# One chunk's bias a head added on TensorE in full fp32 instead of multiplied in by POOL

## The chip, the cores and the metric

The kernel runs on the 8 NeuronCores of one Trainium2 chip. The cores exchange nothing: core c computes 512 of the 4096 tokens, half of one sequence, and needs the keys and values of the whole sequence of 1024. The metric is the device time of one execution, in microseconds, of the slowest core. One profiled execution shows one core, the slowest, unless another is named.

## The reference

The input x is (4, 1024, 128). The block is attention with a relative position bias, then a mixture of experts, each with a layer norm before it and a residual around it.

```
qkv = layernorm(x) @ w_qkv + b_qkv                     # 16 heads of 8
h = relu(rel[..., None] * w1[0] + b1)                  # rel = sign(i-j) * log1p(|i-j|), 32 hidden
bias = transpose(h @ w2 + b2)                          # one value per head and distance
attn = softmax(q @ k.T / sqrt(8) + bias)
x = x + (attn @ v) @ w_out + b_out
g = sigmoid(two largest router logits), divided by their sum
x = x + sum over 8 experts of g_e * ((silu(xt @ w_gate) * (xt @ w_up)) @ w_down)
```

The bias of a head depends on the distance of query and key alone, so for each core and head it is one row of 1536 numbers.

## The kernel before

Keys lie on partitions, queries along the free axis. A head's 1024 keys are 8 chunks of 128; for each chunk the scores are a tile of 128 keys by 512 queries. q and k are split into three bf16 parts each and stacked on 72 rows, so that one bf16 matmul gives a product of nearly fp32 accuracy.

The softmax needs each query's maximum of score plus bias. For it TensorE computes every head's scores once more with queries on partitions (`score_max`, L864, two matmuls of 512 columns for each of 4 query tiles), and DVE adds the bias and takes the maximum in one instruction (`take_max`, L646). POOL splits the maxima of a head into two bf16 numbers (`split_maxima`, L391 and L393), TensorE transposes these (`transpose_shift`, L904), and ACT copies them under the query operand (`copy_shift`, L498), as two more rows of it. The scores of the next head (`score_exp`, L882) then come out with the maximum subtracted. This is done one head ahead: the maxima of head u+1 are split on POOL behind chunk 2 of head u (`SPLIT_AT`) and transposed on TensorE at chunk 6 (`SHIFT_AT`).

ACT takes the exponential of each chunk's scores from PSUM into one of 13 buffers `prob` (L521). The bias comes in as a factor. The bias row of a head is loaded as a table `tab` of 128 partitions by 1408 columns, in which partition p starts p numbers later (`load_tab`); ACT makes its exponential `etab` in two halves (L494), and the 512 columns from k * 128 on are the factor of chunk k. The multiplication prob *= etab is done by POOL (L402) or DVE (L672). Which of them takes a chunk stands in a string for each head, one letter a chunk: M is POOL, D is DVE. Head 0 has `FIRST_BY`, head 15 has `LAST_BY`, and the 14 heads between have `BIAS_BY`, with five M and three D. At last `values_product` (L896) multiplies the chunk by the values, which carry a column of ones for the sum: four fp32 matmuls, one for each query tile, side by side in four column groups of the array.

Each engine has one queue and works it off in order. On TensorE the loop goes over groups of four chunks: the four scores with the `score_max` steps between them, then the value products of the four chunks that lie six back (`LAG`). The scores of the exponentials and the transposes of the shifts take turns in two PSUM banks (`exp_ps`, `wait_bank`): a score waits until ACT has read the one two turns before. SP issues the loads in one loop over heads: the table of head h+2, the four loads of the operands of head h+3, then for some heads 512 KB of expert weights. All these share one DMA queue.

After head 15 comes the output projection, the second layer norm, the router and the experts, on TensorE mainly: gate and up projections at L1002 to L1004, down projection at L1015.

TensorE shows an fp32 matmul as two records in the trace (L896: 512 matmuls, 1024 records), a bf16 one as one.

Of the kernel before, what the change touches and what calls it, by code (L numbers as in the profile page):

```python
# [18 lines left out]
HEADS, DH = 16, 8  # L19
RPE = 32  # L20
EXPERTS, HID = 8, 256
P = 128
QUERIES = BATCH * SEQ // CORES
QT = QUERIES // P
KC = SEQ // P
# [3 lines left out]
KROWS = SHIFT_AT_ROW + 2  # L29
# [29 lines left out]


FIRST_BY = "MMMDDDMM"
BIAS_BY = "MDMMDMDM"
LAST_BY = "MMDDDDMD"


def pattern(h):

    return FIRST_BY if h == 0 else LAST_BY if h == HEADS - 1 else BIAS_BY


def by(g):

    return pattern(g // KC)[g % KC]


def done_before(kind, g):

    return sum(by(i) == kind for i in range(g))
# [15 lines left out]
def turn_of(g):  # L94

    return g + 1 + min(HEADS - 1, (g - SHIFT_AT - 1) // KC + 1)
# [7 lines left out]
def build(nc, x_keys, x_queries, rpe_pack, w_pack, row_pack, w_last, w_gate, w_up, w_down, out):  # L104
    q_planes = nc.dram_tensor("q_planes", [HEADS * DH, PLANES, QUERIES], BF16).ap()
    k_planes = nc.dram_tensor("k_planes", [HEADS * DH, PLANES, SEQ], BF16).ap()
    bias_rows = nc.dram_tensor("bias_rows", [HEADS, NREL], FP32).ap()

    with ExitStack() as ctx:
        def sb(name, shape, dt=FP32):  # L110
            return ctx.enter_context(nc.sbuf_tensor(name, shape, dt))

        def sem(name):
            return ctx.enter_context(nc.semaphore(name))
# [16 lines left out]
        ident = sb("ident", [P, P])  # L131
# [18 lines left out]
        rest = [sb(f"rest{i}", [P, 512]) for i in range(3)]  # L150
# [6 lines left out]
        qst = [sb(f"qst{i}", [P, QUERIES], BF16) for i in range(4)]  # L157
        kst = [sb(f"kst{i}", [P, SEQ], BF16) for i in range(4)]
# [4 lines left out]
        shifts = sb("shifts", [P, QT, 2], BF16)  # L163
        ot_sb = [sb(f"ot_sb{i}", [P, P]) for i in range(2)]
        rden = [sb(f"rden{i}", [P, QT]) for i in range(2)]
        oall = xn[0]

        o_t = xt[0]
# [28 lines left out]
        exp_ps = [ps[:, 4 + i, :] for i in range(2)]  # L197
# [31 lines left out]
        planes_stored = sem("planes_stored")  # L229
        qk_loaded = [sem(f"qk_loaded{i}") for i in range(4)]  # L230
        tab_loaded = [sem(f"tab_loaded{i}") for i in range(2)]
        max_scores, max_done = sem("max_scores"), sem("max_done")
        shifts_high, shifts_ready, shift_in_ps, shift_copied = (sem("shifts_high"), sem("shifts_ready"),
                                                                sem("shift_in_ps"), sem("shift_copied"))
        exp_scores, exp_done = sem("exp_scores"), sem("exp_done")
# [28 lines left out]
        def load_head(sp, h):  # L264

            buf = h % 4
            if h < 4:
                sp.wait_ge(cleared, h + 1)
            q, k = q_planes[h * DH, 0, :], k_planes[h * DH, 0, :]
            for r in range(PLANES):  # L270
                rows_of = slice(r * PLANES * DH, (r + 1) * PLANES * DH)
                sp.dma_start(qst[buf][rows_of, :], bass.AP(q.tensor, q.offset + r * QUERIES,
                                                           [[PLANES * QUERIES, DH], [0, PLANES], [1, QUERIES]]))\
                  .then_inc(qk_loaded[buf], 16)
            sp.dma_start(kst[buf][0:ROWS, :], bass.AP(k.tensor, k.offset, [[0, PLANES], [SEQ, PLANES * DH], [1, SEQ]]))\
              .then_inc(qk_loaded[buf], 16)
# [7 lines left out]
        def load_tab(sp, h):  # L284
            row = bias_rows[h, 0:TABW]
            sp.dma_start(tab[h % 2][:, :], bass.AP(row.tensor, row.offset, [[1, P], [1, TABW]]))\
              .then_inc(tab_loaded[h % 2], 16)

        def load_weights(sp, i, part):

            half = slice(part * EXPERTS // 2 * HID, (part + 1) * EXPERTS // 2 * HID)
            sp.dma_start(w_raw[i][:, half], (w_gate, w_up, w_down)[i][:, half]).then_inc(w_loaded[i], 16)

        with nc.Block() as block:
            @block.sync
            def _(sp):
                def load_keys(i):
                    sp.dma_start(xk[:, 4 * i:4 * i + 4, :], x_keys[:, 4 * i:4 * i + 4, :])\
                      .then_inc(x_loaded[KEYS[i]], 16)

                load_keys(0)
                sp.dma_start(xq[:, :, :], x_queries).then_inc(x_loaded[QS], 16)
                load_keys(1)
                sp.dma_start(w_all[:, :], w_pack).then_inc(small_loaded, 16)
                sp.dma_start(rows[:, :], row_pack.partition_broadcast(P)).then_inc(rows_loaded, 16)

                sp.wait_ge(bias_ready, 1)
                sp.dma_start(bias_rows.rearrange("h (j c) -> (h j) c", j=RQ), bias[:, :]).then_inc(bias_stored, 16)
                sp.wait_ge(bias_stored, 16)
                load_tab(sp, 0)  # L310
                load_tab(sp, 1)

                for n in range(PLANES):
                    sp.wait_ge(plane_ready[QS][n], 1)
                sp.dma_start(q_planes, qp[:, :, :]).then_inc(planes_stored, 16)
                for i in KEYS:
                    for n in range(PLANES):
                        sp.wait_ge(plane_ready[i][n], 1)
                sp.dma_start(k_planes, kp[:, :, :]).then_inc(planes_stored, 16)
                sp.wait_ge(planes_stored, 2 * 16)  # L320
                load_head(sp, 2)
                for h in range(HEADS):
                    if h + 2 < HEADS:

                        sp.wait_ge(max_done, (h + 1) * QT)
                        sp.wait_ge(etab_made, 2 * (h + 1))
                        load_tab(sp, h + 2)
                    if h + 3 < HEADS:

                        if h >= 1:  # L330
                            sp.wait_ge(exp_scores, h * KC)
                        load_head(sp, h + 3)
                    if h in WEIGHTS_LOADED:
                        load_weights(sp, *WEIGHTS_LOADED[h])
                    if h == TAIL_LOADED:
                        sp.dma_start(w_tail[:, :, :], w_last).then_inc(tail_loaded, 16)
                for q in range(0, QT, 2):
                    sp.wait_ge(added, (EXPERTS - 1) * QT + q + 2)
                    sp.dma_start(out[:, q:q + 2, :], y[:, q:q + 2, :])\
                      .then_inc(stored, 16)  # L340
                sp.wait_ge(stored, QT // 2 * 16)
# [449 lines left out]
            def _(pe):  # L791
# [80 lines left out]
                def wait_bank(turn):  # L872

                    if turn >= 2:
                        pe.wait_ge(*users[turn - 2])

                def score_exp(g):
                    u, k = g // KC, g % KC
                    if k == 0:
                        pe.wait_ge(shift_copied, u + 1)  # L880
                    wait_bank(turn_of(g))
                    nc.tensor.matmul(exp_ps[turn_of(g) % 2], kst[u % 4][0:KROWS, k * P:(k + 1) * P],  # L882
                                     qst[u % 4][0:KROWS, :], start=True, stop=True).then_inc(exp_scores, 1)

                def values_product(g):
                    u, k = g // KC, g % KC
                    if by(g) == "M":
                        pe.wait_ge(pool_multiplied, done_before("M", g + 1))
                    else:
                        pe.wait_ge(dve_multiplied, done_before("D", g + 1))  # L890
                    if g == 0:
                        pe.wait_ge(v_ready, 2)
                    if k == 0 and u >= 2:
                        pe.wait_ge(norm_done, u - 1)
                    for j in range(QT):
                        last = nc.tensor.matmul(ot_ps[u % 2][VW * j:VW * j + VW, :], vall[:, k, u, :],  # L896
                                                prob[g % PROBS][:, j * P:(j + 1) * P], start=k == 0, stop=k == KC - 1)
                    last.then_inc(pv_done, 1)
# [43 lines left out]
                for base in range(0, STEPS + GROUP, GROUP):  # L942
                    for g in range(base, base + GROUP):
                        u, k = g // KC, g % KC
# [11 lines left out]
                for g in range(STEPS + GROUP - LAG, STEPS):  # L956
                    values_product(g)
# [5 lines left out]
                for q in range(QT):  # L963
                    last = nc.tensor.matmul(tail_ps[q // 2][:, q % 2, :], ot_sb[(HEADS - 1) % 2][:, :], w_tail[:, q, :],
                                            start=True, stop=True)
                last.then_inc(tail_in_ps, 1)
                keep_busy(IDLE2, idle2_ps)
                for q in range(QT):
                    pe.wait_ge(yn_ready, q + 1)
                    last = nc.tensor.transpose(yt_ps[q // 2][:, q % 2 * P:(q % 2 + 1) * P], yn[:, q, :], ident[:, :])  # L970
# [122 lines left out]
```

## Time and profile before

| | us |
|---|---|
| median of 3 runs | 229.58 (229.25 to 229.66) |
| the profiled execution | 230.79 |
| its span on the slowest core (core 7) | 229.0 |
| spans of the other cores | 220.8 to 227.6 |
| TensorE busy | 195.3 (85%) |
| DVE busy | 178.2 (78%) |
| POOL busy | 150.8 (66%) |
| ACT busy | 130.7 (57%) |

The span goes from a core's first instruction to its last. PE is TensorE, PEld its weight loads, which overlap with matmuls; DVE is VectorE, ACT ScalarE, POOL GpSimd, SP the queue that issues the loads. Attention takes the span from about 34 to 168 us, the experts the time from 180 us on. The granted clock is given as a share of TensorE's full clock of 2.4 GHz; 0.50 is 1.2 GHz. Records of single instructions overlap a little at their ends, since the end of a pipelined instruction is later than the start of the next: the distance of two starts tells what one costs in a stream, and its own length what the first to wait for it sees.

### The profile page before, as it was taken

To read this page: it belongs to the slowest core of one execution; us is meant where nothing else is said; L and a number is where in the kernel's file an instruction comes from. 1 tells how busy PE (TensorE), PEld (TensorE's weight loads), DVE (VectorE), ACT (ScalarE), POOL (GpSimd) and SP (SyncE) were. 2 spreads that over 40 slices of the span, in tenths; PEclk is the share of its full clock that TensorE was granted. 3 is DMA by queue.
4 is the path that set the end of the run, shared out by engine and by line. 5 is a ranking of instruction groups with operands and counts; after the bars stand their busy time and mean duration, and the time that the engine had idled before them with its cause. 6 is when DMAs were issued, how large, how long until landed. Compare 5 with 4: busy or idle time off the path is not lost.

```text
span 229.0 us, 4830 instructions; the slowest of 8 cores (220.8 to 229.0 us)
## 1 busy us (share of the span) xinstructions
PE 195.3 (85%) x1730; PEld 117.2 (51%) x1730; DVE 178.2 (78%) x369; ACT 130.7 (57%) x239; POOL 150.8 (66%) x166
## 2 busy tenths in 40 slices
PE   6478888999978879977997997797876799999994
PEld 6233542345433434533544443353466487998993
DVE  6863598979998877989599698959935447678775
ACT  2123556769969768987798798878540122322320
POOL 8532205688999999999999999999963506200000
PEclk9955796569999988998898899979979659889889
DMA  6308415522984685497145145000000000000001
GB/s 140 107 17 253 169 54 162 158 81 99 241 197 159 176 221 152 150 242 206 45 142 150 43 146 150 3 3 0 3 3 0 0 0 0 0 3 1 0 3 46
DMA packets 7250, 21.31 MB, mean 93 GB/s; under 512 B 922, under 2 KB 2506, under 8 KB 7226
## 3 DMA queue, kind: packets, MB, share of 16 engines
q1 hardware_dynamic: 7082, 20.77, 31.7%
q10 hardware_dynamic: 144, 0.23, 0.6%
q8 instruction: 14, 0.23, 0.4%
q14 instruction: 10, 0.08, 0.1%
HBM read 19.46 MB, written 1.54 MB: 92 GB/s over the span
## 4 chain that ended last, share of the span: by engine, by line
PE 50%; POOL 14%; issue 12%; ACT 11%; DVE 8%; DMA 3%; ACTq 0%; DVEq 0%; POOLq 0%
POOL prob L402 10%; ACT prob L521 8%; PE ps L882 7%; PE ps L896 7%; PE ps L864 6%; PE ps L1015 6%; PE ps L1002 3%; PE ps L1004 3%; PE ps L1003 3%; PE ps L803 3%; DMA xk<-x_keys 3%; POOL shifts L393 3%; PE ps L904 2%; PE ps L819 2%; ACT tables L494 1%
## 5 line engine op out<-in xcount | busy, mean ns | idle before, releaser
L402 POOL TENSOR_TENSOR prob<-prob,tables 128x512 f32<-128x512 f32 x78 | 111.5, 1456 | 6.9 <-ACT prob L521 6.3
L646 DVE CUSTOM_DVE_ANT_0 ps<-ps,tables 128x1024 f32<-128x1024 f32 x64 | 77.8, 1234 | 17.6 <-PE ps L864 17.1
L521 ACT ACTIVATE prob<-ps 128x512 f32<-128x512 f32 x128 | 73.0, 599 | 12.0 <-PE ps L882 9.5
L882 PE MATMUL ps<-qst,kst 98*128 98x512 bf16 x128 | 52.2, 421 | 4.4 <-ACT prob L521 2.6
L672 DVE TENSOR_TENSOR prob<-prob,tables 128x512 f32<-128x512 f32 x50 | 43.2, 872 | 0.6 <-ACT prob L521 0.6
L864 PE MATMUL ps<-kst,qst 72*128 72x512 bf16 x128 | 42.0, 415 | 1.7 <-DVE row_max L646 1.0
L896 PE MATMUL ps<-prob,vall 128*32 128x128 f32 x1024 | 39.6, 299 | 1.1 <-DVE prob L672 0.8
L896 PEld LDWEIGHTS ps<-prob,vall 128*32 128x32 f32 x1024 | 28.9, 119 | 11.6 <-issue 6.9
L882 PEld LDWEIGHTS ps<-qst,kst 98*128 98x128 bf16 x128 | 12.6, 100 | 36.8 <-ACT prob L521 22.0
L545 ACT ACTIVATE prob<-ps 128x512 f32<-128x512 f32 x16 | 9.6, 597 | 30.0 <-PE ps L1004 26.9
L494 ACT ACTIVATE tables<-tables 128x704 f32<-128x704 f32 x32 | 24.9, 782 | 0.0
L777 DVE TENSOR_TENSOR prob<-ps,prob 128x512 f32<-128x512 f32 x16 | 11.1, 692 | 12.1 <-ACT prob L545 12.1
L864 PEld LDWEIGHTS ps<-kst,qst 72*128 72x128 bf16 x128 | 13.1, 105 | 12.7 <-issue 5.1
L1015 PEld LDWEIGHTS ps<-w_raw,tables 128*128 128x128 f32 x128 | 17.5, 203 | 1.7 <-DVE tables L781 0.6
L1015 PE MATMUL ps<-w_raw,tables 128*128 128x128 f32 x128 | 17.7, 287 | 0.4 <-DVE tables L781 0.4
L498 ACT COPY qst<-ps 2x512 bf16<-2x512 bf16 x16 | 9.3, 578 | 12.5 <-PE ps L904 12.3
L904 PE MATMUL ps<-identb,shifts 128*2 128x128 bf16 x64 | 6.5, 226 | 10.9 <-POOL shifts L393 10.3
L1002 PE MATMUL ps<-yt_high,w_high 128*128 128x512 f32 x30 | 14.4, 479 | 0.2 <-DVE tables L781 0.2
L904 PEld LDWEIGHTS ps<-identb,shifts 128*2 128x2 bf16 x64 | 3.6, 84 | 18.5 <-ACT prob L521 16.0
L1003 PE MATMUL ps<-yt_low,w_high 128*128 128x512 f32 x30 | 13.0, 434 | 0.0
L1004 PE MATMUL ps<-yt_high,w_low 128*128 128x512 f32 x30 | 12.9, 431 | 0.0
L391 POOL CAST shifts<-row_max 128x4 bf16<-128x4 f32 x16 | 5.6, 349 | 10.2 <-DVE row_max L646 9.9
(131 smaller groups left out, 218.8 us busy)
## 6 DMA issues: line engine op xcount, KB each, us to landing
tables<-bias_rows SPq DMA_DIRECT2D x16, 704.0 KB, 5.8
kst<-k_planes SPq DMA_DIRECT2D x14, 144.0 KB
w_raw<-w_gate SPq DMA_DIRECT2D x2, 512.0 KB, 5.9
w_raw<-w_up SPq DMA_DIRECT2D x2, 512.0 KB, 6.3
w_raw<-w_down SPq DMA_DIRECT2D x2, 512.0 KB, 6.5
qst<-q_planes SPq DMA_DIRECT2D x42, 24.0 KB
k_planes<-kp SPq DMA_DIRECT2D x1, 768.0 KB, 3.5
xk<-x_keys SPq DMA_DIRECT2D x2, 256.0 KB, 6.2
```

Source lines behind the costliest of these rows:

```text
L402: pool.tensor_tensor(prob[g % PROBS][:, :], prob[g % PROBS][:, :], etab[u % ETABS][:, k * P:k * P + QUERIES], ALU.mult).then_inc(pool_mult ...
L494: nc.scalar.activation(etab[h % ETABS][:, cols], tab[h % 2][:, cols], ACT.Exp).then_inc(etab_made, 1)
L521: nc.scalar.activation(prob[g % PROBS][:, :], exp_ps[turn_of(g) % 2], ACT.Exp).then_inc(exp_done, 1)
L646: nc.vector.tensor_tensor_reduce(out=max_ps[a % 2], in0=max_ps[a % 2], in1=tab[u % 2][:, q * P:q * P + SEQ], scale=1.0, scalar=-3.0e38, op ...
L672: nc.vector.tensor_tensor(prob[g % PROBS][:, :], prob[g % PROBS][:, :], etab[u % ETABS][:, k * P:k * P + QUERIES], ALU.mult)\
L864: last = nc.tensor.matmul(max_ps[a % 2][:, c * 512:(c + 1) * 512], qst[u % 4][0:ROWS, q * P:(q + 1) * P], kst[u % 4][0:ROWS, c * 512:(c + ...
L882: nc.tensor.matmul(exp_ps[turn_of(g) % 2], kst[u % 4][0:KROWS, k * P:(k + 1) * P], qst[u % 4][0:KROWS, :], start=True, stop=True).then_inc ...
L896: last = nc.tensor.matmul(ot_ps[u % 2][VW * j:VW * j + VW, :], vall[:, k, u, :], prob[g % PROBS][:, j * P:(j + 1) * P], start=k == 0, stop ...
L1002: nc.tensor.matmul(gu_ps[c][i], w_high[i][:, cols], yt_high[:, :], start=True, stop=False)
L1003: nc.tensor.matmul(gu_ps[c][i], w_high[i][:, cols], yt_low[:, :], start=False, stop=False)
L1004: last = nc.tensor.matmul(gu_ps[c][i], w_low[i][:, cols], yt_high[:, :], start=False, stop=True)
L1015: last = nc.tensor.matmul(down_ps[(2 * e + part) % 4][:, q % 2 * P:(q % 2 + 1) * P], hidden[e % HB][c][:, q * P:(q + 1) * P], w_raw[2][:, ...
```

## The change

In the 14 heads of `BIAS_BY` chunk 3 gets the letter P. Its bias is loaded by itself, 128 partitions by 512 columns of fp32 in the same staggered form, into one of two buffers that are free after the projections (`rest[1]`, `rest[2]`). TensorE adds it to the scores in PSUM by a second matmul with the fp32 identity, before ACT reads them. The exponential then holds the bias, and nobody multiplies the chunk; its value product waits for ACT. The added load is a fifth one in SP's round of a head.

```diff
-BIAS_BY = "MDMMDMDM"
+BIAS_BY = "MDMPDMDM"
+P_AT = BIAS_BY.index("P")
...
+        chunk_bias = rest[1:3]
...
+        def load_chunk_bias(sp, h):
+            row = bias_rows[h, P_AT * P:P_AT * P + QUERIES]
+            sp.dma_start(chunk_bias[h % 2][:, :], bass.AP(row.tensor, row.offset, [[1, P], [1, QUERIES]]))\
+              .then_inc(chunk_loaded[h % 2], 16)
...
                         load_head(sp, h + 3)
+                    if 1 <= h + 1 < HEADS - 1:
+
+                        if h + 3 >= HEADS:
+                            sp.wait_ge(exp_scores, h * KC)
+                        load_chunk_bias(sp, h + 1)
                     if h in WEIGHTS_LOADED:
...
-                    nc.tensor.matmul(exp_ps[turn_of(g) % 2], kst[u % 4][0:KROWS, k * P:(k + 1) * P],
-                                     qst[u % 4][0:KROWS, :], start=True, stop=True).then_inc(exp_scores, 1)
+                    last = nc.tensor.matmul(exp_ps[turn_of(g) % 2], kst[u % 4][0:KROWS, k * P:(k + 1) * P],
+                                            qst[u % 4][0:KROWS, :], start=True, stop=by(g) != "P")
+                    if by(g) == "P":
+                        pe.wait_ge(chunk_loaded[u % 2], ((u - 1) // 2 + 1) * 16)
+                        last = nc.tensor.matmul(exp_ps[turn_of(g) % 2], ident[:, :], chunk_bias[u % 2][:, :],
+                                                start=False, stop=True)
+                    last.then_inc(exp_scores, 1)
...
                         pe.wait_ge(pool_multiplied, done_before("M", g + 1))
+                    elif by(g) == "P":
+                        pe.wait_ge(exp_done, g + 1)
                     else:
```

On TensorE, the first group of four chunks of a head, with the first value products behind it. L882 is a chunk's score, L864 the scores for the maxima, L896 the value products; 128x512 and 32x128 are the outputs. Before:

```order
L882 MATMUL ps<-qst,kst 128x512 [waits shift_copied]
L864 MATMUL ps<-kst,qst 128x512 [waits max_done]
L864 MATMUL ps<-kst,qst 128x512
L882 MATMUL ps<-qst,kst 128x512 [waits exp_done] x2
L864 MATMUL ps<-kst,qst 128x512 [waits max_done]
L864 MATMUL ps<-kst,qst 128x512
L882 MATMUL ps<-qst,kst 128x512 [waits exp_done]
L896 MATMUL ps<-prob,vall 32x128 [waits pool_multiplied]
```

The same place after the change, where the lines have other numbers (L895 for L882, L877 for L864, L916 for L896) and L899 is the new matmul:

```order
L895 MATMUL ps<-qst,kst 128x512 [waits shift_copied]
L877 MATMUL ps<-kst,qst 128x512 [waits max_done]
L877 MATMUL ps<-kst,qst 128x512
L895 MATMUL ps<-qst,kst 128x512 [waits exp_done] x2
L877 MATMUL ps<-kst,qst 128x512 [waits max_done]
L877 MATMUL ps<-kst,qst 128x512
L895 MATMUL ps<-qst,kst 128x512 [waits exp_done]
L899 MATMUL ps<-rest,ident 128x512 [waits chunk_loaded1]
L916 MATMUL ps<-prob,vall 32x128 [waits pool_multiplied]
```

One matmul has come in, between the score of chunk 3 and the value products of the head before; everything behind it keeps its order.

On POOL, one head: the multiplies between two splits of the maxima. Before:

```order
L402 TENSOR_TENSOR prob<-prob,tables 128x512 [waits exp_done,etab_made] x5
L391 CAST shifts<-row_max 128x4 [waits shift_in_ps,max_done]
L393 TENSOR_TENSOR shifts<-row_max,shifts 128x4 [waits shifts_high]
L402 TENSOR_TENSOR prob<-prob,tables 128x512 [waits exp_done,etab_made] x5
L391 CAST shifts<-row_max 128x4 [waits shift_in_ps,max_done]
```

After (L415 for L402, L404 for L391, L406 for L393):

```order
L415 TENSOR_TENSOR prob<-prob,tables 128x512 [waits exp_done,etab_made] x4
L404 CAST shifts<-row_max 128x4 [waits shift_in_ps,max_done]
L406 TENSOR_TENSOR shifts<-row_max,shifts 128x4 [waits shifts_high]
L415 TENSOR_TENSOR prob<-prob,tables 128x512 [waits exp_done,etab_made] x4
L404 CAST shifts<-row_max 128x4 [waits shift_in_ps,max_done]
```

Between two splits there stood the multiplies of chunks 3, 5 and 7 and of the next head's 0 and 2; the first of them is gone.

## Rows read from the trace of the kernel before

**Rows 1.** The page: busy time by engine, granted clock by slice, chain by engine.
```profile
PE 195.3 (85%) x1730; PEld 117.2 (51%) x1730; DVE 178.2 (78%) x369; ACT 130.7 (57%) x239; POOL 150.8 (66%) x166
...
PEclk9955796569999988998898899979979659889889
...
PE 50%; POOL 14%; issue 12%; ACT 11%; DVE 8%; DMA 3%; ACTq 0%; DVEq 0%; POOLq 0%
```
**Rows 2.** Busy time by stretch: the attention heads (the columns are in its first line).
```profile
core 7: us, PE busy (x) PEld busy (x) DVE busy (x) ACT busy (x) POOL busy (x), PEclk, DMA share, GB/s
51.70:156.60 104.90, 91.84 (x1103) 44.65 (x1103) 91.21 (x170) 88.16 (x165) 102.09 (x91) 0.93 0.50 137
```
**Rows 3.** Groups of instructions on POOL, 51.7 to 156.6 us (busy, mean ns | idle before).
```profile
L402 POOL TENSOR_TENSOR prob<-prob,tables 128x512 f32<-128x512 f32 x65 | 92.7, 1453 | 1.8 <-ACT prob L521 1.5
L393 POOL TENSOR_TENSOR shifts<-row_max,shifts 128x4 bf16<-128x4 f32 x13 | 7.1, 543 | 1.1
L391 POOL CAST shifts<-row_max 128x4 bf16<-128x4 f32 x13 | 4.7, 360 | 0.1
```
**Rows 4.** Waits from 43 to 157 us: us in total, times, longest.
```profile
PEld ps L882 <- ACT prob L521: 17.1, 36, 1.0
...
PE ps L904 <- POOL shifts L393: 10.3, 10, 1.6
```
**Rows 5.** Timeline of TensorE's matmuls, one head: start, us, what [idle before].
```profile
75.14 0.38 PE L904 MATMUL ps<-identb,shifts 128*2 128x128 bf16 x4 [1.14 <-POOL shifts L393]
...
78.75 0.38 PE L882 MATMUL ps<-qst,kst 98*128 98x512 bf16 x1
79.06 1.08 PE L896 MATMUL ps<-prob,vall 128*32 128x128 f32 x32
...
83.12 0.38 PE L904 MATMUL ps<-identb,shifts 128*2 128x128 bf16 x4 [1.14 <-POOL shifts L393]
```
**Rows 6.** The same view: transposes of the maxima in other heads.
```profile
42.59 0.58 PE L904 MATMUL ps<-identb,shifts 128*2 128x128 bf16 x4
...
51.68 0.38 PE L904 MATMUL ps<-identb,shifts 128*2 128x128 bf16 x4
...
91.49 0.38 PE L904 MATMUL ps<-identb,shifts 128*2 128x128 bf16 x4 [0.18 <-ACT prob L521]
...
148.30 0.38 PE L904 MATMUL ps<-identb,shifts 128*2 128x128 bf16 x4 [1.14 <-POOL shifts L393]
...
156.56 0.38 PE L904 MATMUL ps<-identb,shifts 128*2 128x128 bf16 x4 [0.55 <-POOL shifts L393]
```
**Rows 7.** Busy time by stretch: one head, two stretches at half clock, experts.
```profile
74.00:83.00 9.00, 6.65 (x85) 3.23 (x85) 8.06 (x17) 6.70 (x13) 8.84 (x11) 1.00 0.70 169
83.90:87.10 3.20, 3.20 (x36) 1.78 (x33) 0.84 (x3) 2.24 (x5) 3.20 (x4) 0.50 0.78 270
...
148.80:152.00 3.20, 3.20 (x36) 1.82 (x36) 1.12 (x3) 2.11 (x4) 3.20 (x3) 0.50 0.02 5
196.00:205.00 9.00, 9.00 (x48) 8.03 (x48) 6.91 (x15) 1.82 (x4) 0.00 (x0) 0.81 0.01 2
```
**Rows 8.** fp32 matmuls elsewhere: from the chain, a line's durations (min/median/max), a timeline.
```profile
192.34 0.89 PE ps L1015 x8
...
L1015 PEld LDWEIGHTS ps<-w_raw,tables x128: 186/192/223, 191.9 to 225.8; 128*128 128x128 f32 x128
...
14.02 2.05 PE L803 MATMUL ps<-xt,w_all 128*128 128x512 f32 x2 [0.77 <-ACT xt L451]
```
**Rows 9.** Timelines of ACT and DVE in the head of rows 5.
```profile
76.16 0.60 ACT L521 ACTIVATE prob<-ps 128x512 f32<-128x512 f32 x1
...
77.65 1.23 DVE L646 CUSTOM_DVE_ANT_0 ps<-ps,tables 128x1024 f32<-128x1024 f32 x1 [0.88 <-PE ps L864]
```
**Rows 10.** Timeline of SP's issues, the last loads of a round and the next table.
```profile
86.77 0.48 SPq L292 DMA_DIRECT2D w_raw<-w_down  x1
89.84 0.33 SPq L286 DMA_DIRECT2D tables<-bias_rows  x1
```

More of the change, by code:

```diff
@@ L231, in build @@
         tab_loaded = [sem(f"tab_loaded{i}") for i in range(2)]
+        chunk_loaded = [sem(f"chunk_loaded{i}") for i in range(2)]
         max_scores, max_done = sem("max_scores"), sem("max_done")
```

## The prediction, made before the changed kernel was run

> **What bounds the kernel now.** I read the page first, then each engine's busy time over the attention stage, then who waited for whom, then one head instruction by instruction, and last the granted clock. Over the whole span TensorE is the busiest, and half of the chain that ended last is its own [rows 1]; that is an average over stages. Between 51.7 and 156.6 us POOL is busy 102.1 of 104.9 us, TensorE 91.8, DVE 91.2 and ACT 88.2 [rows 2]. POOL alone has nothing left there, and its row has 65 multiplies of 1.453 us and 13 pairs of splitting instructions for 13 heads [rows 3].
>
> How POOL holds the others is seen in the waits: TensorE waited 10.3 us, in 10 heads, for POOL's split of the row maxima [rows 4]. The split stands in POOL's queue behind five multiplies, and TensorE transposes it at chunk 6. In one head at full clock the transposes start at 75.14 and the next ones at 83.12, 7.98 us later, of which the last 1.14 us are that wait [rows 5]. The other form of head is the one after 83.12: its next transposes come at 91.49, 8.37 us later, and wait for no POOL [rows 6]. There the clock stood at 1.2 GHz (granted 0.50) from 83.9 to 87.1 [rows 7]. The stage has four such stretches, each of 3.2 us or more; two are shown. The lost work is made good out of slack that POOL's slowness had left, so now they cost little.
>
> The thirteen heads from 51.68 to 156.56 us take 104.88 us, 8.07 each [rows 6].
>
> **The change part by part.** POOL loses one multiply of 1.43 us in each of 14 heads, 92.7 / 65 from [rows 3]. Its share of a head goes from 102.1 / 13 = 7.85 to 6.4 us, and the split comes that much earlier. So the 1.14 us of waiting go: a full-clock head needs 7.98 - 1.14 = 6.84 us from TensorE.
>
> TensorE gains one fp32 matmul of 128x512 in those heads. An fp32 matmul stands in the trace as two records. No row has this form in this stage. The nearest is the down product: eight fp32 records of 128 columns, 1024 columns, take 0.89 us at full clock, back to back [rows 8]; two records of 512 are 1024 columns too. I take 0.89 us. Below, it could be nothing where it falls into TensorE's waits for ACT, 17.1 us over 36 places [rows 4]. Above, the weights of the identity may stay uncovered (0.19 us, the load of the same form [rows 8]) with 0.2 us until the products after it start: 1.28 us. The same form standing alone at half clock took 2.05 us [rows 8], as an upper end at that clock. I choose 0.89 because the row of the down product has a load ahead of every record and still shows none of them, and because the place is such a stream: the score at 78.75, then 32 records of values at 79.06 [rows 5].
>
> Sum of a head: 6.84 + 0.89 = 7.73 us. What is late next? DVE idled only 0.88 us in that head [rows 9], so it needs 7.98 - 0.88 = 7.10; ACT 88.2 / 13 = 6.8; POOL 6.4. TensorE sets the pace. On the way ACT's exponential of chunk 3 starts 0.9 later, and the table half and the exponentials in its queue behind it; TensorE's scores of chunks 4 and 5 move as much, so ACT's delay adds nothing of its own. The split has to be there at chunk 6. If POOL begins chunk 7's multiply when its exponential is done (76.16 + 0.60 [rows 9]), that one, those of chunks 0 and 2 at 1.45 each and a split of 0.9 ((7.1 + 4.7) / 13 [rows 3]) end at 82.0; TensorE comes to its transposes at 83.12 - 1.14 + 0.89 = 82.9. So 0.9 us are left, and the wait is gone.
>
> The DMAs: 14 of 256 KB. SP issues each in about what the table's takes, 0.33 us, behind the four loads of a head. In one round SP had issued the last of its loads by 86.77 + 0.48 = 87.25 and went on at 89.84 with the table [rows 10], so 2.6 us lie free and cover it; without that cover a table would start 0.3 us late, ahead of a use most of a head later. The load itself has about a whole head before its product. The DMA share is 0.50 over the stage [rows 2]; 256 KB a head is 31 GB/s more on 137. I cost both at nothing. The value product of the changed chunk waits for ACT alone, four chunks or more after it: nothing.
>
> The sum over the stage. Head 1 runs at half clock before its chunk 3, 9.09 us from 42.59 to 51.68, and no wait for POOL stands before its transposes [rows 6]: its matmul adds all, 2 x 0.89 = 1.78. The other thirteen: 13 x 7.73 = 100.5 against 104.9, so 4.4 less. Together 2.6 us less. This counts on no stretch at half clock within the thirteen. Each of the shown ones began just after a gap of TensorE: the one of 83.9 after the wait that ended at 83.12, the one of 148.8 after the wait that ended at 148.30 [rows 5 to 7]. These gaps are what the change takes away. The Trainium skill (TensorE: Matmul & The Clock Gate, HAM oscillation) also has it that idle gaps between bursts bring the lower clock and activity releases it; by that rule the stretches go, and here the trace agrees in where they begin.
>
> The last head, the experts and the start are untouched. Against its own time, 230.79 us (span 229.0), the sum gives 228.2; against the median of the runs, 229.58, it gives **227.0 us**.
>
> **The rivals.** (1) The half clock stays, and now costs. The mean granted clock of the stage is 0.93 [rows 2], so 0.07 x 104.9 = 7.3 us of TensorE's time were lost and mostly hidden. With TensorE as the bound nothing hides them: -2.6 + 7.3 = +4.7, 234.3 us, slower. It decides from one and a half such stretches of 1.8 us each (7.3 / 4), in the slowest core. For it: in the same stage the clock did not fall after every gap (74 to 83 us is at 1.00, gap included [rows 7]), so the gap isn't all of its cause. Against: no gap over 0.3 us would be left.
>
> (2) The denser stage is held below full clock. From 196 to 205 us, where TensorE is busy without a break, the granted clock is 0.81, between the two levels [rows 7]. With 6.84 + 0.89 us of work in 7.73, attention would be nearly as dense; a head would need 1.5 us more. Over half of the stage: 13 x 1.5 / 2 = 9.8, so +7.2, 236.8 us. Against it: the slices of the page show the four dips of attention, and between them 0.9 or more [rows 1]; the values fill 32 columns of the array and not 128. The Trainium skill (TensorE: Matmul & The Clock Gate, the peak-current limiter) says that a die whose cores run dense matmuls is held at 13/16 of the clock; that is the 0.81 of the experts, and by that rule alone this change would be slower.
>
> (3) The matmul costs more, and the change nets out. At 1.05 us a head 13 x 7.89 = 102.6, which with 2.1 for head 1 is no change, 229.4 us; at the upper end of 1.28, 13 x 8.12 + 2.6 gives +3.2, 232.8.
>
> (4) It costs less: half of it goes into the waits for ACT, 7.3 us a head, nearer to DVE's 7.10. 13 x 7.3 = 94.9, so -10.0 + 1.8 = -8.2, 221.4 us. DVE's 7.10 is the floor.
>
> **How the numbers follow.** Forecast, 225.5 to 228.8 us: 0.50. Rival 4, 220 to 225.5: 0.11. Rival 3: 0.12 at no change and 0.05 at its upper end. Rival 1: 0.16. Rival 2: 0.06. Faster by over 0.2% is the forecast and rival 4: 0.61. Within 0.2% (about 0.5 us, what a measurement can tell from nothing): 0.12. Slower: 0.27. The range reaches down into rival 4 to 222.5 and up past one or two kept stretches to 232.5; the rest of rivals 1 and 2 and the low end of 4 are left out. The likeliest case's own range is 225.5 to 228.8.
>
> **What would show it.** Right: POOL's busy share in the stage falls to some 83%; TensorE's wait for the split is gone or under 0.3 us a head; the transposes come 7.7 us apart; the new fp32 records span 0.9 us up to the values behind them; the granted clock of the stage is near 1.00. Wrong: heads at 7.7 us with a clock under 0.95 (rival 1), a clock of 0.81 in the stage (rival 2), more than 1 us from the chunk's score to the values (rival 3), DVE without idle time (rival 4), or a wait for the new loads, which I cost at nothing.

## The result and the profile after

The ratio of the changed kernel's time to that of the kernel before is 0.9891, with a 95% interval of 0.9856 to 0.9925: 2.5 us faster (229.57 x 0.0109). 2.6 us had been forecast. A second set of runs gave 0.988 (0.980 to 0.996). The ratio counts only executions whose two dies ended within 1% of each other and that lay within 1.5% of the fastest, which are 5 of the changed kernel's 21, and so it favours those in which few loads came late. Over all 21 executions of each kernel the medians are 229.41 and 229.57 us, a gain of 0.2 us, and the extremes 225.08 to 232.25 (with one more at 239.16, in which the four cores of one die were long together) against 228.22 to 232.03. Why the spread grew is the larger part of what follows.

The page of the profiled execution (228.03 us, span 226.2 on core 1): busy time, granted clock, and the chain by engine and by line.

```profile
PE 201.8 (89%) x1758; PEld 117.3 (52%) x1758; DVE 182.6 (81%) x369; ACT 130.1 (58%) x239; POOL 132.0 (58%) x152
...
PEclk9955895559999999799999999999999758999999
...
PE 68%; ACT 10%; DVE 8%; issue 7%; DMA 4%; POOL 1%; DVEq 0%; ACTq 0%; POOLq 0%; SPq 0%
PE ps L895 12%; PE ps L916 12%; PE ps L877 8%; ACT prob L534 7%; PE ps L899 6%; PE ps L1035 6%; DMA tables<-bias_rows 4%; PE ps L1022 3%; PE ps L1024 3%; PE ps L1023 3%; PE ps L816 3%; PE ps L838 3%; PE ps L832 2%; DVE prob L685 2%; PE ps L810 1%
```

POOL's share of the chain has gone from 14% [rows 1] to 1%. TensorE's new matmul L899 is on it with 6%, and so is a DMA of a table with 4%; the 3% of DMA in [rows 1] were the load of x at the start. The stretch that answers to [rows 2] on core 2, a core with little waiting for loads (same columns):

```profile
52.30:153.70 101.40, 97.42 (x1128) 46.14 (x1127) 97.55 (x170) 86.92 (x165) 85.93 (x78) 1.00 0.59 175
```

The thirteen heads take 101.4 us instead of 104.9, POOL's share is 85% (83% forecast), and the clock is 1.00, where core 7 had 0.93. One of its heads answers to [rows 5]; this one is of core 1, timeline of TensorE's matmuls:

```profile
61.04 0.38 PE L924 MATMUL ps<-identb,shifts 128*2 128x128 bf16 x4
...
64.66 0.38 PE L895 MATMUL ps<-qst,kst 98*128 98x512 bf16 x1
64.88 1.02 PE L899 MATMUL ps<-rest,ident 128*128 128x512 f32 x2
65.83 1.08 PE L916 MATMUL ps<-prob,vall 128*32 128x128 f32 x32
...
68.67 0.38 PE L924 MATMUL ps<-identb,shifts 128*2 128x128 bf16 x4
```

The transposes come 7.63 us apart, without the 1.14 us of waiting for POOL. From the chunk's score to the values behind it there are now 1.17 us, against 0.31 in [rows 5]: the matmul costs 0.86, where 0.89 was taken.

The same core, 20 us later. This is the chain from 83 to 96 us, pieces in order of time:

```profile
74.92 9.85 DMA tables<-bias_rows
...
87.53 1.14 DVE ps L659
...
88.78 0.61 PE ps L877 x2
...
89.81 1.71 PE ps L899 x2
```

A table issued at 74.92 landed 9.85 us later; the longest before was 7.7 on core 7 and 8.6 on any core. DVE began its maximum late, TensorE stood for it, and the fp32 matmul then took 1.71 us instead of 0.86. TensorE's timeline and the row of the clock tell why:

```profile
88.78 0.61 PE L877 MATMUL ps<-kst,qst 72*128 72x512 bf16 x2 [1.60 <-DVE row_max L659]
```

```profile
90.00:92.00 2.00, 2.00 (x14) 0.52 (x16) 2.00 (x6) 0.44 (x1) 0.68 (x2) 0.50 0.61 154
```

A gap of 1.60 us, and the clock fell to 1.2 GHz, as before the change after gaps of 1.14 [rows 5 to 7]. This one head took 11.28 us, 3.6 more than its neighbours, though DVE's longest wait for a table was 1.8 us: here a late load cost its wait and the half clock behind it.

Taken over all eight cores, attention falls into three parts. Each figure is a mean of the starts of the transposes and of the output's first matmul in the eight timelines:

| part | before | after | difference | forecast |
|---|---|---|---|---|
| from head 0's transposes to head 1's | 9.41 | 10.11 | +0.70 | +1.78 |
| the next thirteen | 105.05 | 102.59 | -2.46 | -4.4 |
| from the last transposes to the output projection (before: without core 2, which ran it at half clock) | 11.16 | 10.43 | -0.72 | 0 |

The sum is -2.5 us. It agrees with the forecast, but its parts do not, and the experiments show why. Attention is not the whole difference of these two profiles: from the output projection on, where nothing was changed, the cores take 58.6 us on the mean before and 56.5 after, with clocks of 0.81 to 1.00 before and 0.88 to 1.00 after from 180 to 215 us. The shorter span of the slowest core (226.2 against 229.0) comes from there, 57.5 us (core 1) against 61.4 (core 7).

### The profile page after: what moved, and what is told of

Read it like the earlier page. It is cut to its first block, busy times and chain, and to the rows that moved or that the text cites. A ratio compares the mean times of both kernels' runs of the same rounds, so it can differ in the third digit from the quotient of the medians.

```text
span 226.2 us, 4872 instructions; the slowest of 8 cores (218.5 to 226.2 us)
## 1 busy us (share of the span) xinstructions
PE 201.8 (89%) x1758; PEld 117.3 (52%) x1758; DVE 182.6 (81%) x369; ACT 130.1 (58%) x239; POOL 132.0 (58%) x152
## 4 chain that ended last, share of the span: by engine, by line
PE 68%; ACT 10%; DVE 8%; issue 7%; DMA 4%; POOL 1%; DVEq 0%; ACTq 0%; POOLq 0%; SPq 0%
PE ps L895 12%; PE ps L916 12%; PE ps L877 8%; ACT prob L534 7%; PE ps L899 6%; PE ps L1035 6%; DMA tables<-bias_rows 4%; PE ps L1022 3%; PE ps L1024 3%; PE ps L1023 3%; PE ps L816 3%; PE ps L838 3%; PE ps L832 2%; DVE prob L685 2%; PE ps L810 1%
## 5 line engine op out<-in xcount | busy, mean ns | idle before, releaser
L415 POOL TENSOR_TENSOR prob<-prob,tables 128x512 f32<-128x512 f32 x64 | 93.3, 1481 | 25.7 <-ACT prob L534 25.7
L895 PE MATMUL ps<-qst,kst 98*128 98x512 bf16 x128 | 51.3, 411 | 4.7 <-ACT prob L534 2.0
L685 DVE TENSOR_TENSOR prob<-prob,tables 128x512 f32<-128x512 f32 x50 | 48.2, 973 | 0.9 <-ACT prob L534 0.9
L877 PE MATMUL ps<-kst,qst 72*128 72x512 bf16 x128 | 40.8, 404 | 3.4 <-DVE row_max L659 2.6
L916 PE MATMUL ps<-prob,vall 128*32 128x128 f32 x1024 | 36.9, 286 | 0.4 <-DVE prob L685 0.4
L916 PEld LDWEIGHTS ps<-prob,vall 128*32 128x32 f32 x1024 | 27.2, 114 | 17.5 <-issue 10.0
L895 PEld LDWEIGHTS ps<-qst,kst 98*128 98x128 bf16 x128 | 12.4, 99 | 36.5 <-ACT prob L534 23.8
L877 PEld LDWEIGHTS ps<-kst,qst 72*128 72x128 bf16 x128 | 12.5, 103 | 14.0 <-DVE row_max L659 4.1
L1035 PEld LDWEIGHTS ps<-w_raw,tables 128*128 128x128 f32 x128 | 16.4, 191 | 1.7 <-DVE tables L794 0.6
L899 PE MATMUL ps<-rest,ident 128*128 128x512 f32 x28 | 16.1, 658 | 0.0
L404 POOL CAST shifts<-row_max 128x4 bf16<-128x4 f32 x16 | 8.6, 540 | 11.5 <-DVE row_max L659 11.1
L794 DVE TENSOR_TENSOR tables<-ps,prob 128x512 f32<-128x512 f32 x16 | 11.1, 692 | 1.2
L425 POOL TENSOR_TENSOR w_low<-w_raw,w_high 128x256 fp32r<-128x256 f32 x16 | 11.5, 751 | 0.0
```

Of the source, the lines that this page charges most:

```text
L415: pool.tensor_tensor(prob[g % PROBS][:, :], prob[g % PROBS][:, :], etab[u % ETABS][:, k * P:k * P + QUERIES], ALU.mult).then_inc(pool_mult ...
L685: nc.vector.tensor_tensor(prob[g % PROBS][:, :], prob[g % PROBS][:, :], etab[u % ETABS][:, k * P:k * P + QUERIES], ALU.mult)\
L877: last = nc.tensor.matmul(max_ps[a % 2][:, c * 512:(c + 1) * 512], qst[u % 4][0:ROWS, q * P:(q + 1) * P], kst[u % 4][0:ROWS, c * 512:(c + ...
L895: last = nc.tensor.matmul(exp_ps[turn_of(g) % 2], kst[u % 4][0:KROWS, k * P:(k + 1) * P], qst[u % 4][0:KROWS, :], start=True, stop=by(g) ! ...
L899: last = nc.tensor.matmul(exp_ps[turn_of(g) % 2], ident[:, :], chunk_bias[u % 2][:, :], start=False, stop=True)
L1035: last = nc.tensor.matmul(down_ps[(2 * e + part) % 4][:, q % 2 * P:(q % 2 + 1) * P], hidden[e % HB][c][:, q * P:(q + 1) * P], w_raw[2][:, ...
```

## The experiments

All are compared with the kernel before, by the same ratio as above, with 95% intervals. Diffs are against the changed kernel, and "..." marks lines left out. The theory was the ledger of the prediction (POOL's wait gone, TensorE 0.9 us more a head, half-clock stretches gone), corrected by the profile after: the new loads, which had been costed at nothing, take part of it. The rival was that the loads are hidden and the clock alone makes both the gain and the long executions.

**The mark.** The changed kernel again.

> The changed kernel once more, as the mark for the others. Both theories: 0.989 of before, 227 us, with some cores that wait 1 to 3.5 us for a table or a chunk's bias between 50 and 100 us.

0.988 (0.980 to 0.996). Here cores 6 and 7 each lost one head to a late table, 13.23 and 13.65 us instead of 7.94, and these are the two longest spans, 224.6 and 227.2 us; core 4 never waited for a load and has the shortest, 217.2. Seven cores waited, core 7 for tables 6.6 us in all, more than the 1 to 3.5 expected. Over all six executions the eight cores take 222.5 us on the mean against 224.8 before, and the slowest core 228.3 against 229.2: the cores gain 2.3 us, and the slowest keeps 0.9 of it.

Late tables are not tied to a core: in the first profile the heads that lost most were of cores 1, 7 and 0 (11.28, 9.70 and 9.26 us). They are tied to a place. In the four profiles with this order of loads (this one, the first, and the two of ACT's work below) every head past head 1 that lost over 1 us is one of heads 6 to 8. There the tables of heads 7 to 9 are wanted, which SP issues in rounds 5 to 7, behind the weights of the round before.

**The loads taken out.**

```diff
-                    if 1 <= h + 1 < HEADS - 1:
...
+                    if h < 2:
                         load_chunk_bias(sp, h + 1)
...
-                        pe.wait_ge(chunk_loaded[u % 2], ((u - 1) // 2 + 1) * 16)
+                        pe.wait_ge(chunk_loaded[u % 2], 16)
```

> The changed kernel, but only the biases of heads 1 and 2 are loaded and every later head adds one of these two (12 of 14 loads left out, so the bias of chunk 3 is another head's). Theory: the loads cost 1 to 4 us in the slowest core, since tables land late behind them; without them 223 to 225.5 us, a narrower spread, and no wait of DVE for a table after 50 us. Rival (the loads are hidden, and the slow runs are those of the clock): 227 us as the changed kernel.

0.978 (0.974 to 0.983), and all six executions between 223.4 and 224.9 us. No core waited over 1.0 us in all for a table or a chunk. So the 12 loads left out cost some 2.3 us by the ratios (0.988 to 0.978, whose intervals come within 0.003 of each other), and 4.2 by the medians over all executions (228.3 to 224.2). They also make the wider spread: six executions lie within 1.5 us here and within 4.2 with the loads. The theory holds, the rival falls. The thirteen heads take 101.4 us in every core.

**The loads alone.** POOL multiplies five chunks again, as in the kernel before, and the loads come and are waited for:

```diff
-BIAS_BY = "MDMPDMDM"
-P_AT = BIAS_BY.index("P")
+BIAS_BY = "MDMMDMDM"
+P_AT = 3
...
-                    if by(g) == "P":
+                    if k == P_AT and 0 < u < HEADS - 1:
                         pe.wait_ge(chunk_loaded[u % 2], ((u - 1) // 2 + 1) * 16)
-                        last = nc.tensor.matmul(exp_ps[turn_of(g) % 2], ident[:, :], chunk_bias[u % 2][:, :],
-                                                start=False, stop=True)
```

> The kernel before (POOL multiplies five chunks) with the 14 loads added and waited for at chunk 3, and no matmul. Theory: a head of 8.1 us leaves the tables 0.5 us more than one of 7.64, so a few waits of under 1 us and 229.6 to 231 us. Rival (loads hidden): 229.6 and not a wait for a table. If the loads take from POOL or DVE by contention in SBUF: multiplies over 1.50 us and a head over 8.2.

1.0067 (1.0021 to 1.0114): 1.5 us slower, inside the range of the theory. The waits came in one to seven places a core, and not all under 1 us: up to 2.7, with single heads of 9.9 to 10.4 us (the kernel before has some of 9.6 to 9.9 with no wait for a load). POOL's multiplies took 1.46 us on core 7, as before, so the loads do not slow POOL; DVE's took 0.84 instead of 0.78. The stage of the longest core, to be read beside [rows 2]:

```profile
51.70:156.60 104.90, 92.08 (x1102) 44.83 (x1101) 91.79 (x170) 87.42 (x164) 99.65 (x88) 0.93 0.68 167
```

The DMA share is 0.68 instead of 0.50, and the clock is at 0.93 as before.

**POOL's relief alone**, with neither matmul nor load:

```diff
-                        load_chunk_bias(sp, h + 1)
...
-                    if by(g) == "P":
-                        pe.wait_ge(chunk_loaded[u % 2], ((u - 1) // 2 + 1) * 16)
-                        last = nc.tensor.matmul(exp_ps[turn_of(g) % 2], ident[:, :], chunk_bias[u % 2][:, :],
-                                                start=False, stop=True)
```

> POOL multiplies four chunks, and nobody adds the bias of chunk 3: no load, no matmul (that bias is left out). It gives the relief alone. Theory: 6.84 to 7.1 us a head, as DVE needs 7.10; 13 x 1.0 less, with head 1: 215 to 217 us, and the difference to the run with two loads is the matmul's price, 14 x 0.9 = 12 less what ACT's waits took: 8 to 11 us. Rival (POOL's wait was not the bound, the clock was): no more than 4 us under before.

0.950 (0.945 to 0.955), 11.4 us, and 217.8 us where the theory had 217 at most. The rival falls. Once they are steady, the heads are 7.06 us apart ahead of head 6 and 7.13 behind, and one row tells what sets that (core 0, columns as in rows 2):

```profile
70.00:140.00 70.00, 66.33 (x847) 31.71 (x845) 70.00 (x128) 66.86 (x127) 61.80 (x60) 1.00 0.52 155
```

DVE is busy 70.00 of 70.00 us. The floor of 7.10 that was read from one gap of 0.88 us [rows 9] stands. Against the run with two loads the matmul costs 0.57 us a head (7.63 - 7.06) ahead of head 6 and 0.81 (7.94 - 7.13) from there, less than its own 0.86; DVE's bound hides a part, and from head 6 ACT's cast (below) adds to it. By the ratios the matmul costs 6.4 us (0.978 to 0.950), under the 8 to 11 expected. In four cores tables were late here too, by up to 1.0 us, with none of the new loads: the shorter head alone brings some of it.

**The matmul, with POOL still at five.**

```diff
-BIAS_BY = "MDMPDMDM"
-P_AT = BIAS_BY.index("P")
+BIAS_BY = "MDMMDMDM"
+P_AT = 3
...
+                    if h < 2:
                         load_chunk_bias(sp, h + 1)
...
-                    if by(g) == "P":
+                    if k == P_AT and 0 < u < HEADS - 1:
```

> TensorE adds a bias to chunk 3 and POOL multiplies that chunk all the same (the chunk gets a bias twice); two loads as in the run before with two loads. It gives the denser TensorE without POOL's relief. Theory: POOL stays the bound at 7.85 to 8.2 us a head, TensorE's wait for the split shrinks from 1.14 to about 0.3, the half-clock stretches go, and the time is that of before or up to 1 us more: 229 to 231 us. Rival (the gain of the change came from the clock alone, which a denser TensorE keeps up): 227 us or less.

0.997 (0.995 to 0.999): neither. The gain is a third of the rival's, and not the theory's loss. Its stage (core 6) and one transpose of core 0:

```profile
60.00:150.00 90.00, 84.67 (x997) 41.02 (x994) 85.61 (x147) 75.95 (x144) 89.11 (x79) 1.00 0.48 149
```

```profile
91.03 0.38 PE L921 MATMUL ps<-identb,shifts 128*2 128x128 bf16 x4 [0.36 <-POOL shifts L403]
```

POOL is busy 89.1 of 90.0 us and sets 8.05 us a head, steadily, where the kernel before had 7.98 and, at half clock, 8.37. TensorE's wait is 0.36 us and the clock of the stage is 1.00, with no relief for POOL. This run closes TensorE's gaps by filling them with work, so it does not tell whether the short gaps or the added work keep the clock. The 0.7 us are what the clock gives back less what the matmul costs. From the last transposes to the output five of the eight cores take 11.3 us, as before, against 10.4 with four multiplies; so the 0.7 us that attention gains at its end come from POOL's shorter queue.

**ACT's table half one chunk earlier.**

```diff
-EXP_AT, EXP_COLS = (7, 3), TABW // 2
+EXP_AT, EXP_COLS = (7, 2), TABW // 2
```

> The changed kernel, with ACT's second half of the next exponential table made behind chunk 2 instead of behind chunk 3, where ACT now idles 0.97 us for the fp32 matmul. Theory: ACT's 0.7 us of table work falls into that idle time, heads 6 to 13 go from 7.94 to about 7.65 us and those ahead stay at 7.64 or fall by 0.1: 2 to 3 us less than the changed kernel, 224.5 to 225.5. Rival (TensorE alone sets the pace): no change, 227 us.

Heads of 7.63 and 7.94 us, as without the edit; the theory falls. The ratio, 0.985 (0.980 to 0.990), can't be told from the changed kernel's. ACT's timeline, core 0:

```profile
63.53 0.60 ACT L534 ACTIVATE prob<-ps 128x512 f32<-128x512 f32 x1 [0.29 <-PE ps L899]
64.86 1.74 ACT L534 ACTIVATE prob<-ps 128x512 f32<-128x512 f32 x3 [0.73 <-PE ps L895]
```

The table half did fill the wait for the matmul, down to 0.29 us from 0.97, and 0.73 came back as a wait for the next score. That ACT's work between chunks 3 and 4 had been lying beside TensorE's values already is the likely reason; it was not tried by itself.

**ACT's cast two chunks earlier.** What remained was the step from 7.64 to 7.94 us at head 6, where ACT begins to cast the experts' weights.

```diff
-WEIGHTS_AT, WEIGHTS_FROM = 4, 6
+WEIGHTS_AT, WEIGHTS_FROM = 2, 6
```

> The changed kernel, with ACT's cast of a piece of the weights (0.5 us in heads 6 to 13) behind chunk 2 instead of behind chunk 4. Theory: the step from 7.64 to 7.94 us a head is this cast, which holds back the exponential of chunk 5 and so TensorE's transposes; behind chunk 2 it falls into ACT's 0.97 us of waiting for the fp32 matmul, so heads 6 to 13 go to 7.64 too, 2.4 us less than the changed kernel in a core without late loads. Rival (the step is the DMA traffic or the end of a table's room): 7.94 as before.

All heads without a late load are 7.63 or 7.64 us, and the shortest core is at 213.4 us. The theory holds. ACT's timeline, first of the changed kernel (core 2), then of this one (core 3):

```profile
120.82 0.60 ACT L534 ACTIVATE prob<-ps 128x512 f32<-128x512 f32 x1
121.31 0.61 ACT L495 CAST w_high<-w_raw 128x512 fp32r<-128x512 f32 x1
121.82 1.09 ACT L534 ACTIVATE prob<-ps 128x512 f32<-128x512 f32 x2
```

```profile
121.43 0.65 ACT L495 CAST w_high<-w_raw 128x512 fp32r<-128x512 f32 x1
122.54 0.60 ACT L534 ACTIVATE prob<-ps 128x512 f32<-128x512 f32 x1 [0.46 <-PE ps L899]
```

In the first, the cast stands between the exponentials of chunks 4 and 5, and TensorE's transposes wait for the latter (0.18 us of it still show there). In the second it lies in ACT's wait for the fp32 matmul, of which 0.46 us are left. The kernel's ratio, 0.986 (0.981 to 0.992), shows nothing of it; in the profiled execution three cores lost a head each to late loads (12.45, 14.63 and 13.14 us). A faster head wants its tables sooner.

**The loads in another order.** First the weights behind the table, then also spread over heads 2 to 11, then also the chunk's bias ahead of the operands:

```diff
                         load_tab(sp, h + 2)
+                    if h in WEIGHTS_LOADED:
+                        load_weights(sp, *WEIGHTS_LOADED[h])
...
-                    if h in WEIGHTS_LOADED:
-                        load_weights(sp, *WEIGHTS_LOADED[h])
```

> The changed kernel, with the 512 KB of weights of a head issued right after the next table instead of right before it, so that no table stands behind them in the queue. Theory: DVE's waits for tables go or shrink under 0.5 us and the time comes near to that of two loads: 224.5 to 226 us. Rival (the bytes as such are too many, not their order): 227 us, tables as late as before.

> As the run before, and the six loads of weights spread over heads 2 to 11 instead of 2 to 7. Theory: the order was enough, the same 224.5 to 226 us. Rival (the bytes as such): better than the order alone by 1 us or more.

> The changed kernel with the loads alone in another order: weights behind the table and spread over heads 2 to 11, and the bias of chunk 3 ahead of the four operand loads of a head instead of behind them. Theory: neither a table nor a chunk's bias comes late, and the time is that of two loads, 0.976 to 0.980 of before, 224 to 225 us. Rival (the bytes as such): waits for the chunk's bias or a table stay in some cores, 0.982 or more.

0.982 (0.978 to 0.986), 0.984 (0.980 to 0.988) and 0.990 (0.985 to 0.996). The run of the table half, whose heads are those of the changed kernel, gave 0.985 in the same set as the first two, so these show no gain in the ratio, and the third shows none either. Over all executions of that set the first two stand at 225.2 and 225.4 us and the table half at 228.1, so the order may save some 3 us that the ratio does not count; with six executions each this is not settled. The first order came out in the range of its theory (0.982 x 229.5 = 225.5 us). The waits for loads of the core that had most of them, first order, then third:

```profile
PEld ps L899 <- DMA rest<-bias_rows: 3.3, 3, 1.4
```

```profile
DVE ps L659 <- DMA tables<-bias_rows: 5.4, 4, 2.2
```

With the weights behind the table and the chunk's bias last, no table was late by more than 0.3 us, and the chunk's bias was, by up to 1.4 us (0.8 with the weights spread). With the bias moved forward the tables were late again, in four cores. My theory that an order exists in which nothing is late is not borne out by these: each order had a late load, and the order decided which. Spreading the weights brought nothing over the order alone.

**Both together.** The cast behind chunk 2, with the third order of loads and with the second:

> The run with the loads in the new order and the cast behind chunk 2, both. Theory: 13 heads of 7.64 us, 2.4 us under the run with the loads alone: 0.966 to 0.970 of before, 221.5 to 222.8 us. Rival: whatever of the two does not hold by itself is missing here as well.

> The changed kernel with the weights behind the table and spread over heads 2 to 11 (the bias of chunk 3 left behind the operand loads) and the cast behind chunk 2. Theory: this order showed no late table in any core and waits for the chunk's bias of 0.8 us at most, so with heads of 7.64 us: 0.966 to 0.972 of before. Rival (late loads are chance, set by the bytes of all eight cores and not by the order): late tables here too, and no better than 0.970.

0.970 (0.964 to 0.977) and 0.974 (0.969 to 0.979). Both beat the kernel before and the changed kernel clear of their intervals; which is the better isn't settled, as they ran on different chips. The first is at the upper end of its theory. It gains more than the cast and the order did alone (0.986 and 0.990), and six of its cores still waited for a table, by 1.6 us at most; why so much less was lost is open. The second missed its theory (0.972 at most). All heads without a late load are 7.64 us in both. In the second no core waited for a table, which speaks against its rival, and its slowest core, 5, waited for the chunk's bias longer than the 0.8 us of the theory:

```profile
PEld ps L899 <- DMA rest<-bias_rows: 4.8, 3, 2.4
```

## Why the prediction came out as it did

- **POOL bounds the heads.** Right: with its relief alone the kernel is 5% faster, and with five multiplies left to POOL the heads settle at 8.05 us.
- **A clean head is 7.98 - 1.14 + 0.89 = 7.73 us.** Right within 0.1: 7.63 ahead of head 6. The matmul's 0.89 from the down product's row was 0.86, between the chunk's score and the values. The price in a stream was the right row to take; the upper end, with the load of the identity uncovered, doesn't occur.
- **ACT's delay adds nothing of its own.** Wrong from head 6 on: in eight heads the cast holds back chunk 5's exponential, 0.30 us each, 2.4 us in all. The head I had worked out, from 75 to 83 us, has no cast in it. The cast moved shows it.
- **The half-clock stretches go.** Right: the thirteen heads stand at 1.00 in seven cores, and the one that fell did so after a late table had opened a gap of 1.60 us. The run with POOL at five shows that TensorE's fuller stream does it (from 60 to 150 us no gap over 0.4 us, and 94% busy) and not POOL's relief. Here the trace agrees with what the Trainium skill (TensorE: Matmul & The Clock Gate, HAM oscillation) says of idle gaps between bursts.
- **Head 1 pays the matmul at half clock.** The matmul did take 1.84 us there (43.58 to 45.42 in core 3), against 1.78; but the head grew by 0.70 on the mean of the cores, not by 1.78. I had taken it from core 7, where it was 9.09, and the cores before spread from 8.94 to 10.27. Where the other 1.1 us are covered was not tried; a part only moved, as the interval ahead of it, in which nothing was changed, grew from 7.54 to 7.90 us.
- **The last head is untouched.** Wrong by 0.7 us to the good: POOL's queue is shorter there too.
- **The loads cost nothing.** Wrong, and this is the step that matters for the runs: 2.3 us by the ratios, 4.2 over all executions, and extremes 7 us apart instead of 4, the one of 239.16 us aside. It is also the last of the prediction's own signs of being wrong, a wait for the new loads. I had asked whether SP has time to issue them and whether the new load lands before its own use. I had not asked what they do to the table behind them in the same queue, whose landing took 4.2 to 7.7 us before (core 7) and up to 9.9 after (core 1), while a shorter head wants it sooner. The mean share of 0.50 says nothing of the heads in which the weights are loaded too.
- **The rivals.** The clock of 0.81 in attention did not come (rival 2): in the profile after no core fell below 1.00 in the thirteen heads but for the stretch named, at 97 us of busy TensorE in 101. The limit that the Trainium skill (TensorE: Matmul & The Clock Gate, the peak-current limiter) states for dense matmuls on a die did not reach this stage in any profiled execution. The execution of 239.16 us was not profiled; the four cores of one die had a mean clock of 0.80 to 0.83 in it, and the kernel before has such an execution too (232.22 us, 0.78 to 0.80), so it is no mark of the change. By the letter of one sign rival 3 would have come, as more than 1 us lies between the chunk's score and the values (1.17); but that sign left out the 0.31 us that lay between them before, and the matmul itself cost 0.86. Rival 4 had DVE's floor right, but a head of 7.3 us was not reached.

The total came out near by luck, because misses of both signs cancelled: to the good 1.1 in head 1, 0.7 at the end, 13 x 0.1 in the clean heads and some 0.3 in small terms; to the bad 2.4 by the cast and, on the mean of the cores, 1.2 by the loads (102.6 - 101.4). And it came out near only by the ratio: over all executions the median of 229.41 us is above the range of the likeliest case, 225.5 to 228.8.

## What to carry to other kernels

When a bound engine is relieved, work out the head with everything that comes round only in some heads: the cast and the weight loads lie in eight and six of sixteen, and the one head that was read closely had no cast and waited for no load. A load is costed by its own landing and by what it pushes back in its queue, in the heads where the queue is fullest; and for eight cores the slowest counts, so a wait that hits a core now and then costs more than its mean (here 1.2 us on the mean of the cores in one profile, 2.3 to 4.2 in the kernel's time). Work added to an engine that waits can pay for itself by the clock, as it did with POOL still at five; with POOL relieved, where TensorE sets the pace, it cost 6.4 us.

## What the runs showed of the hardware

- The same 704 KB table took 4.4 to 9.9 us to land in one execution of one core, and single heads in other runs lost up to 7 us (14.63 instead of 7.64, of which 5.1 are DVE's longest wait for a table and the clock was at 0.72 from 100 to 112 us). What makes a single transfer that late was not tried. The bytes alone don't tell it, since other cores passed the same heads with the same loads without a wait.
- TensorE fell to 1.2 GHz after gaps of 1.60 us and of 1.14, though not after every one of such a length: the one of 1.14 that ended at 75.14 before, and gaps of 1.00 (core 0) and 1.21 us (core 7) after, left it at full clock. In every profiled core whose longest gap from 56 to 150 us was 1.04 us or less, the clock of that stretch was 1.00.
- A DVE multiply of 128x512 took 0.77 us on the mean in the attention heads before and 0.94 after (core 2), with POOL idler than before: in one head they took 1.49 us (at 60.20, 0.33 us behind the start of a POOL multiply), 0.71 and 0.65. Less work on POOL did not make DVE's faster.
